# Three fp32r passes for layer 2 and part of layer 1 of the MLP at the end of a DLRM kernel

## The diff under test

The four fp32 products of every layer 2 bank, and the products of r1 and r2 in the second half's layer 1, become three fp32r passes each. The operands are split into a high half (ScalarE, a copy to fp32r) and a low half (VectorE, the value less its high half). The halves of wt2, of two thirds of wt1 and of h1 are laid over the buffers of W1, those of r1 and r2 over x1's. ScalarE writes relu(h1 + b) as the high half; VectorE computes the biased value again into a scratch buffer, and subtracts the high half in a second operation. ScalarE does the split of wt1 between the third and the fourth bank of the first half. The h1 buffer now holds one half of the samples, so the second half's first write waits for layer 2 of the first. In the second half's layer 1 the fp32 product with r3 comes last.

```diff
@@ -85,6 +85,7 @@
 L1_BANKS = ((6, 0, 1, 2), (3, 4, 0, 1))
 L2_BANKS = ((6, 2), (3, 4))
 L3_BANKS = (7, 2)
+HIGH_LOW = ((0, 0), (1, 0), (0, 1))
 
 SAMPLES = P // GROUPS
 FOUR = P // SAMPLES
@@ -169,7 +170,11 @@
         terms_flat = terms[:, :, :, :].rearrange("p a t g -> p (a t g)")
         w0_a, w0_b = (terms_flat[0:KR, i * KT * G:(i + 1) * KT * G] for i in range(2))
 
-        h1 = terms_flat[:, 0:2 * H1 // P * 512].rearrange("p (h c n) -> p h c n", h=2, c=H1 // P)
+        w1_parts = (w1_high, w1_low)
+        h1_hl = [w[:, 0:2048].rearrange("p (c n) -> p c n", n=512) for w in w1_parts]
+        wt2_hl = [w[:, 2048:3072].rearrange("p (k n) -> p k n", n=H2) for w in w1_parts]
+        wt1_hl = [w[:, 3072:4096].rearrange("p (k n) -> p k n", n=H1) for w in w1_parts]
+        r_hl = [x1_high, x1_low]
         h2 = prods[:, 0:2 * H2 // P, :].rearrange("p (h c) n -> p h c n", h=2)
         y_row = x0_cols[0:1, 0:B]
 
@@ -224,7 +229,13 @@
         s_wdl = sem("dense_weights_low")
         s_w1p = sem("w1_in_psum")
         s_h1 = sem("h1_summed")
-        s_h1e = sem("h1_stored")
+        s_h1e = sem("h1_high_ready")
+        s_h1f = sem("h1_biased")
+        s_h1l = sem("h1_low_ready")
+        s_wth = sem("mlp_weight_highs_ready")
+        s_wtl = sem("mlp_weight_lows_ready")
+        s_rh = sem("r_highs_ready")
+        s_rl = sem("r_lows_ready")
         s_h2 = sem("h2_summed")
         s_h2e = sem("h2_stored")
         s_out = sem("y_summed")
@@ -571,7 +582,14 @@
             def layer1(h):
 
                 cols = slice(h * 512, (h + 1) * 512)
-                terms1 = [(wt1[:, k, :], x) for k, x in enumerate((r1, r2, r3))] + [(wt1_stack, dense_t)]
+                if h == 0:
+                    terms1 = [(wt1[:, k, :], x[:, cols]) for k, x in enumerate((r1, r2, r3))]
+                    terms1.append((wt1_stack, dense_t[:, cols]))
+                else:
+                    pe.wait_ge(s_wtl, 2)
+                    terms1 = [(wt1_hl[i][:, k, :], r_hl[j][:, k, :]) for k in range(2) for i, j in HIGH_LOW]
+                    terms1.append((wt1_stack, dense_t[:, cols]))
+                    terms1.append((wt1[:, 2, :], r3[:, cols]))
                 for c, bank in enumerate(L1_BANKS[h]):
                     if h == 0 and bank < RING:
                         pe.wait_ge(s_ya, NBATCH * STEPS * NA + CREDIT_A)
@@ -579,18 +597,22 @@
                     for k, (w, x) in enumerate(terms1):
                         if w is wt1_stack:
                             pe.wait_ge(s_wdl, 1)
-                        mm = nc.tensor.matmul(ps[:, bank, :], w[:, c * P:(c + 1) * P], x[:, cols],
+                        if h == 1 and c == 0 and k in (0, 3):
+                            pe.wait_ge(s_rl, (0, 3).index(k) + 1)
+                        mm = nc.tensor.matmul(ps[:, bank, :], w[:, c * P:(c + 1) * P], x,
                                               start=(k == 0), stop=(k == len(terms1) - 1))
                     mm.then_inc(s_h1, 1)
 
             def layer2(h):
 
+                pe.wait_ge(s_wtl, 1)
                 for c, bank in enumerate(L2_BANKS[h]):
                     for k in range(H1 // P):
                         if c == 0:
-                            pe.wait_ge(s_h1e, 4 * h + k + 1)
-                        mm = nc.tensor.matmul(ps[:, bank, :], wt2[:, k, c * P:(c + 1) * P],
-                                              h1[:, h, k, :], start=(k == 0), stop=(k == H1 // P - 1))
+                            pe.wait_ge(s_h1l, 4 * h + k + 1)
+                        for n, (i, j) in enumerate(HIGH_LOW):
+                            mm = nc.tensor.matmul(ps[:, bank, :], wt2_hl[i][:, k, c * P:(c + 1) * P], h1_hl[j][:, k, :],
+                                                  start=(k + n == 0), stop=(k == H1 // P - 1 and n == 2))
                     mm.then_inc(s_h2, 1)
 
             def layer3(h):
@@ -683,10 +705,13 @@
                                      ps[:, S3_BANK, 0:TB * FX].rearrange("p (b f) -> p f b", f=FX),
                                      ACT.Copy).then_inc(s_s3e, 1)
 
-            def store_r(bt):
+            def store_r(bt, split=False):
 
                 act.wait_ge(s_s3e, bt * STEPS + STEPS + CREDIT_S3E)
                 nc.scalar.activation(r2[:, bt * BATCH:(bt + 1) * BATCH], s3[:, F, :], ACT.Copy).then_inc(s_r, 1)
+                if split:
+                    act.wait_ge(s_r, 2 * bt + CREDIT_R + 1)
+                    split_r_high(1)
                 act.wait_ge(s_l3, bt + 1)
                 nc.scalar.activation(r3[:, bt * BATCH:(bt + 1) * BATCH], ps[:, S3_BANK, R3_AT:R3_AT + BATCH],
                                      ACT.Copy).then_inc(s_r, 1)
@@ -738,11 +763,23 @@
                 if u == STEPS + 1:
                     store_r(bt)
 
-            def store_h1(h):
-                for c, bank in enumerate(L1_BANKS[h]):
+            def store_h1(h, banks=range(H1 // P)):
+                for c in banks:
+                    bank = L1_BANKS[h][c]
                     act.wait_ge(s_h1, 4 * h + c + 1)
-                    nc.scalar.activation(h1[:, h, c, :], ps[:, bank, :], ACT.Relu,
+                    if h == 1 and c == 0:
+                        act.wait_ge(s_h2, 2)
+                    nc.scalar.activation(h1_hl[0][:, c, :], ps[:, bank, :], ACT.Relu,
                                          bias=bt1[:, c:c + 1]).then_inc(s_h1e, 1)
+
+            def split_weights(i):
+                high, w = ((wt2_hl[0], wt2), (wt1_hl[0], wt1))[i]
+                act.wait_ge(s_y, NBATCH * STEPS * BANKS)
+                act.wait_ge(s_top, TOP_LOADS)
+                nc.scalar.activation(high, w[:, 0:high.shape[1], :], ACT.Copy).then_inc(s_wth, 1)
+
+            def split_r_high(k):
+                nc.scalar.activation(r_hl[0][:, k, :], (r1, r2)[k][:, 512:1024], ACT.Copy).then_inc(s_rh, 1)
 
             def store_h2(h):
                 for c, bank in enumerate(L2_BANKS[h]):
@@ -762,10 +799,15 @@
             def tail(bt):
                 store_s3(bt, STEPS)
                 split_dense_weights()
-                store_h1(0)
+                split_weights(0)
+                store_h1(0, range(3))
+                split_weights(1)
+                act.wait_ge(s_r1, NGROUP)
+                split_r_high(0)
+                store_h1(0, range(3, 4))
                 store_s3(bt, STEPS + 1)
                 store_h2(0)
-                store_r(bt)
+                store_r(bt, True)
                 store_y(0)
                 store_h1(1)
                 store_h2(1)
@@ -870,10 +912,40 @@
                     if front and now == SPLIT_X1:
                         split_x1(gf, j)
 
+            def split_weights_low(i):
+                dve.wait_ge(s_wth, i + 1)
+                (high, low), w = ((wt2_hl, wt2), (wt1_hl, wt1))[i]
+                nc.vector.tensor_tensor(low, w[:, 0:low.shape[1], :], high.bitcast(F32), ALU.subtract).then_inc(s_wtl, 1)
+
+            def split_r_low(k):
+                dve.wait_ge(s_rh, k + 1)
+                nc.vector.tensor_tensor(r_hl[1][:, k, :], (r1, r2)[k][:, 512:1024], r_hl[0][:, k, :].bitcast(F32),
+                                        ALU.subtract).then_inc(s_rl, 1)
+
+            def split_h1_low(h, banks):
+                for c in banks:
+                    n = 4 * h + c
+                    dve.wait_ge(s_h1e, n + 1)
+                    if n >= 2:
+                        dve.wait_ge(s_h1l, n - 1)
+                    biased = prods[:, 4 + c % 2, :]
+                    nc.vector.tensor_scalar(biased, ps[:, L1_BANKS[h][c], :], bt1[:, c:c + 1], 0.0, ALU.add, ALU.max) \
+                        .then_inc(s_h1f, 1)
+                    dve.wait_ge(s_h1f, n + 1)
+                    nc.vector.tensor_tensor(h1_hl[1][:, c, :], biased, h1_hl[0][:, c, :].bitcast(F32),
+                                            ALU.subtract).then_inc(s_h1l, 1)
+
             def tail(bt):
                 low = wt1_stack[64:96, :]
                 dve.wait_ge(s_wdh, 1)
                 nc.vector.tensor_tensor(low, wt1_dense[64:96, :], low.bitcast(F32), ALU.subtract).then_inc(s_wdl, 1)
+                split_weights_low(0)
+                split_h1_low(0, range(2))
+                split_weights_low(1)
+                split_h1_low(0, range(2, 4))
+                for k in range(2):
+                    split_r_low(k)
+                split_h1_low(1, range(4))
 
             prologue_then_batches(dve, step, prologue, tail)
```

## The program it belongs to

```python
e = jnp.stack([tbl_0[ids[:, 0]], ..., tbl_38[ids[:, 38]]], axis=1)   # 1024 x 39 x 16
x0 = xk = e
for W in (f0, f1, f2):                          # three CIN layers of 128
    z = jnp.einsum('bfd,bgd->bfgd', x0, xk).reshape(b, f * g, d)
    cur = jnp.einsum('bpd,pm->bmd', z, W)
    outs.append(cur); xk = cur
z = jnp.sum(jnp.concatenate(outs, axis=1), axis=-1)                  # 1024 x 384
h = jnp.concatenate([z, dense_ctx], axis=1)                          # 1024 x 400
h = jnp.maximum(h @ W_top1 + b_top1, 0.0)                            # 512
h = jnp.maximum(h @ W_top2 + b_top2, 0.0)                            # 256
y = h @ W_top3
```

## Baseline

| engine | busy us | share of the span |
|---|---|---|
| TensorE, products (PE) | 1247.0 | 97% |
| TensorE, weight loads (PEld) | 963.6 | 75% |
| VectorE (DVE) | 1038.5 | 81% |
| ScalarE (ACT) | 751.1 | 59% |
| GpSimd (POOL) | 951.5 | 74% |

### One profiled run, no edit

One profiled execution on the slowest core, in us unless ns is written; L12 is line 12 of the kernel. 1 busy time (PEld: TensorE's weight loads), 2 busy tenths in 40 slices (PEclk: granted clock), 3 DMA queues, 4 the chain that ended last, 5 costly groups with the idle time before them and its releaser, 6 DMA issues.

```text
span 1280.3 us, 19891 instructions
## 1 busy us (share of the span) xinstructions
PE 1247.0 (97%) x5493; PEld 963.6 (75%) x5493; DVE 1038.5 (81%) x3346; ACT 751.1 (59%) x2422; POOL 951.5 (74%) x844
## 2 busy tenths in 40 slices
PE   1999999999999999999999999999999999999999
PEld 0677778777787778777787777877787777877765
DVE  4789896898868996889969888699978898788830
ACT  4456664666646665666646666466656666466641
POOL 6578886788868886788868888588867888675640
PEclk9999999999999999999999999999999999999999
DMA  7632222122212221122221222222221222111000
GB/s 174 180 102 61 66 69 61 45 54 68 62 57 69 68 60 40 50 61 68 69 54 38 68 61 66 61 68 61 53 48 51 66 69 68 47 44 50 1 1 1
DMA packets 121764, 78.69 MB, mean 61 GB/s; under 512 B 77436, under 2 KB 89826, under 8 KB 121652
## 3 DMA queue, kind: packets, MB, share of 16 engines
q1 hardware_dynamic: 107418, 73.69, 20.4%
q0 software_dynamic: 10240, 2.64, 2.4%
q10 hardware_dynamic: 3994, 1.09, 0.4%
HBM read 18.50 MB, written 2.63 MB: 16 GB/s over the span
## 4 chain that ended last, share of the span: by engine, by line
PE 97%; DMA 1%; POOL 1%; issue 0%; ACTq 0%; ACT 0%; DVE 0%; SPq 0%
PE ps L499 23%; PE ps L503 22%; PE ps L500 22%; PE ps L479 14%; PE ps L526 6%; PE ps L515 5%; PE ps L582 2%; PE ps L592 1%; PE ps L462 1%; POOL x_in L393 1%; DMA x_in<-in_tables,row_at 0%; PE ps L599 0%; ACTq L272 0%; DMA x_rows<-x_in 0%; DMA ids_now<-in_ids 0%
## 5 line engine op out<-in xcount | busy, mean ns | idle before, releaser
L823 DVE SCALAR_TENSOR_TENSOR terms<-ps,x_scal,terms 128x128 f32<-128x128 f32 x2944 | 805.7, 341 | 158.4 <-ACT terms L670 94.5
L670 ACT ACTIVATE terms<-ps,x_scal 128x128 f32<-128x128 f32 x2048 | 585.3, 369 | 370.4 <-PE ps L503 363.6
L417 POOL TENSOR_TENSOR terms<-terms 128x1024 f32<-128x1024 f32 (+2 forms) x384 | 577.4, 1504 | 178.5 <-DVE terms L823 156.3
L499 PE MATMUL ps<-w_high,x_high 128*128 128x512 f32 (+1 forms) x1280 | 581.7, 454 | 2.9 <-DVE x_low L801 2.9
L503 PE MATMUL ps<-w_high,x_low 128*128 128x512 f32 (+1 forms) x1280 | 496.1, 388 | 0.0
L500 PE MATMUL ps<-w_low,x_high 128*128 128x512 f32 (+1 forms) x1280 | 494.3, 386 | 0.0
L393 POOL DMA_INDIRECT x_in<-in_tables,row_at x320 | 305.2, 954 | 81.5 <-issue 65.1
L499 PEld LDWEIGHTS ps<-w_high,x_high 128*128 128x128 f32 x1280 | 240.6, 188 | 82.9 <-issue 20.6
L500 PEld LDWEIGHTS ps<-w_low,x_high 128*128 128x128 f32 x1280 | 241.1, 188 | 77.8 <-issue 29.8
L503 PEld LDWEIGHTS ps<-w_high,x_low 128*128 128x128 f32 x1280 | 240.1, 188 | 50.5
L479 PE MATMUL ps<-prods,w 117*128 117x512 f32 x262 | 136.1, 604 | 5.2 <-DVE prods L789 5.0
(11 more groups left out here) (48 smaller groups left out, 412.7 us busy)
## 6 DMA issues: line engine op xcount, KB each, us to landing
prods<-x_cols SPq DMA_DIRECT2D x189, 234.0 KB
x_cols<-x_rows SPq DMA_DIRECT2D x96, 78.0 KB
x_first<-x_cols SPq DMA_DIRECT2D x95, 78.0 KB
x_in<-in_tables,row_at POOLq DMA_INDIRECT x320
x_diag<-x_scal SPq DMA_DIRECT2D x256, 9.8 KB
x_rows<-x_in SPq DMA_DIRECT2D x32, 80.0 KB
s<-in_f SPq DMA_DIRECT2D x3, 832.0 KB, 11.6
wt<-in_W_top SPq DMA_DIRECT2D x1, 768.0 KB
```

Source lines behind the costliest of these rows:

```text
L417: nc.gpsimd.tensor_tensor(t[:, 0:n], t[:, 0:n], t[:, n:2 * n], ALU.add).then_inc(s_tree, 1)
L499: nc.tensor.matmul(y, x1_high[:, par, at:at + P], high, start=True, stop=False)
L670: op = nc.scalar.activation(terms[:, u % 2, FB * ACT_BANKS.index(q) + i, :], ps[:, (BANKS * u + q) % RING, i * G:(i + 1) * G], ACT.Copy, s ...
L823: nc.vector.scalar_tensor_tensor(out=acc, in0=y, scalar=x0, in1=acc, op0=ALU.mult, op1=ALU.add).then_inc(s_mac, 1)
```

## Measured

The kernel needs nearly the same time, 0.22% less.

The changed kernel takes 1279.5 us (median of 12 runs, 1278.37 to 1282.0), the kernel before 1282.26 us (12 runs, 1281.44 to 1284.96). The ratio is 0.9978, with a 95% interval of 0.9971 to 0.9986: 2.8 us less. The difference is clear of zero; the ratio lies just beyond 0.2%, and its interval reaches to both sides of 0.2%.

What follows compares the result with a forecast made beforehand. TensorE was taken to bound the tail, running without idle from 1228.69 us. 4.1 - 1.0 - 0.6 = 2.5 us less, adjusted slightly for wake-ups and a possibly quick biased copy, gave 1278.9 us, range 1277.7 to 1280.3.

Steps and rivals of the forecast that it cites:

- The gain on TensorE: Layer 2 and the second half's layer 1: 24 products at 0.17 us less each, 4.1 us less on TensorE.
- Layer 1 of the second half was to keep its 1.4 us: Second half's layer 1: its 1.4 us gain stays, since a bank's 2.46 us cover VectorE's 1.4 us.
- In the first half 1.0 us was to be lost: First half's layer 2: TensorE waits for the fourth h1 tile, losing near 1 us of the 1.4 us.
- In the second half 0.6 us was to be lost: Second half's layer 2: last h1 tile ready after 2.4 us against 2.06 us of other work; 0.6 us lost of 1.4.
- the restart: Layer 2 of each half: TensorE starts after a wait only once weights load, 0.24 us in the first half.
- The lost part: Layer 2 of both halves: waits for h1 take 1.0 and 0.6 us off the TensorE gain.
- The feared case: Each half: the h1 chain holds TensorE up by over 2 us, 1281.9 us; strongest way to not faster, no separate chance.

## Looking back

### Why the prediction was right, and which terms were off

The forecast was 1278.9 us, 2.5 us less by its sum and rounded up; measured were 1279.5 us and 2.8 us less (ratio 0.9978, 0.9971 to 0.9986). The main cause is that TensorE, which never idled in the tail before, spends less time on 24 products. An fp32 product of 512 columns is two instructions 0.43 us apart, 0.86 us; its three fp32r passes start 0.23 us apart, 0.69 us. With both parts of the change the tail went from 49.49 to 46.57 us; with layer 2 alone in three passes it is 47.85 us, with layer 1 of the second half alone 48.15 us. The gains of the parts, 1.64 and 1.34 us, make 2.98 us together.

The Trainium skill ("FP8 and Floating Point Precision", section "TensorE Precision Notes") says that true fp32 goes through the array in four passes of high and low parts. The trace has an fp32 product as two instructions and so does not show four passes, but the size fits: by that count a pass would take 0.215 us, an estimate, near the 0.23 us of an fp32r pass. Three passes written by hand leave out low times low, and cost 0.69 us.

Step by step:

- The gain on TensorE was put at 4.1 us. It holds. Layer 2's 24 passes take 6.04 - 0.54 = 5.50 us where no wait is left (the run in which the weight split came after the fourth tile; 0.54 us is the x_diag product, 1239.94 to 1240.48 us in the kernel before), against 6.87 us for eight fp32 products before: 1.37 us for each half. Layer 1's part is 1.34 us, by the run with layer 1 alone in three passes. Together 4.08 us.
- Layer 1 of the second half was to keep its 1.4 us, with VectorE hidden behind each bank. It did, with 1.34 us.
- In the first half 1.0 us was to be lost, because ScalarE and VectorE split 1024 columns of layer 1's weights before VectorE can take the last two h1 tiles. The mechanism is right, the size was too large. Lost were 0.65 us: with that split moved behind the fourth tile, the stretch from the x_diag product to cin3 fell from 6.69 to 6.04 us. The chain of waits of the changed kernel shows it, from the left: start us, us, what.

```profile
1240.41 1.06 ACT w_high L779
...
1241.49 0.03 DVE w_low L918
1241.52 1.11 issue
1242.63 0.75 DVE prods L932
...
1244.02 0.75 DVE prods L932
...
1244.80 0.70 DVE w_low L935
```

  The "issue" of 1.11 us is no wait: VectorE's subtraction of the weights, from 1241.49 us, lasts 1.23 us. The fourth low half was ready at 1245.50 us (1244.80 + 0.70), 1245.50 - 1242.43 = 3.07 us after the start of the x_diag product. The forecast had 1243.25 - 1239.94 = 3.31 us, 0.24 us more. Most of that is ScalarE's split of the weights, which ended at 1241.47 us, 0.96 us ahead of the x_diag product, where the forecast had 0.79 us. VectorE's work behind it took 4.03 us where the forecast had 4.10 us.
- In the second half 0.6 us was to be lost, because the last tile needs ScalarE and two VectorE operations in a row, 2.4 us, against 2.06 us of other passes. Lost were 0.49 us: with the passes on the low half moved last, layer 2 fell from 6.52 to 6.03 us. The chain of the changed kernel there has no gap over 0.04 us:

```profile
1269.92 0.70 ACT w_high L772
...
1270.64 0.76 DVE prods L932
...
1271.43 0.70 DVE w_low L935
```

- The mis-sized term common to both halves is the restart. The forecast added 0.24 us for a weight load after each wait. The trace has TensorE's first pass start 0.04 us after the low half is written, and the next 0.35 us later (1272.17 to 1272.52) where 0.23 is usual: 0.12 us more. A restart thus costs about 0.16 us in all, 0.08 us less than forecast. In the second half this is nearly the whole error: 2.4 + 0.24 - 2.06 = 0.58 us were forecast, and 0.49 us lost.
- The idle stretches in the rows, 0.34 and 0.20 us, are smaller than the losses, since they count from a pass's modelled end, 0.39 us after its start, where the next pass is due after 0.23 us. With these 0.16 us and the 0.12 us of the restart they come to 0.62 and 0.48 us, against 0.65 and 0.49 us lost.
- The lost part was put at 1.6 us, and was 0.65 + 0.49 = 1.14 us. That is why the tail fell by 2.92 us and not by 2.5 us. The final figure, rounded up to 2.7 us below the 1281.62 us of the first three runs, came near the measured difference of 2.8 us partly by luck: the rounding made up for losses that were put too high. The 0.6 us by which the time itself was missed is in the level: the kernel before measured 1282.26 us over more runs.
- The feared case, over 2 us of waiting in each half because the two engines queue behind their splits, did not come. The longest idle stretch that the rows give TensorE in layer 2 is 0.34 us.

### What to carry to other kernels

Replace an fp32 product by three fp32r passes where TensorE never waits, and count its gain by the distance between starts; here 0.17 us for each product of 512 columns. The low half adds two VectorE operations between ScalarE's result and the next layer, so order the passes such that those on the low half come last, and move every split that is needed later behind the last tile that is needed now. Each of these two moves alone brought back more than half of the 1.14 us that the change left (0.99 and 0.65 us); the two together were not run. Where the run times of small parts have overlapping intervals, compare the length of the stage in the traces. Layer 1 of the first half, which no edit touched, took 11.25 or 11.26 us in all six of them.

### What the runs showed of the hardware that was not expected

VectorE's subtraction over 1024 columns with both operands in SBUF took 3.03 us while GpSimd summed its tree, and 1.23 us once GpSimd was idle:

```profile
1232.37 6.25 POOL L428 TENSOR_TENSOR terms<-terms 128x1024 f32<-128x1024 f32 x3 [2.16 <-DVE terms L865]
...
1233.32 3.03 DVE L918 TENSOR_TENSOR w_low<-wt,w_high 128x1024 fp32r<-128x1024 f32 x1 [0.27 <-ACT w_high L779]
...
1241.49 1.23 DVE L918 TENSOR_TENSOR w_low<-wt,w_high 128x1024 fp32r<-128x1024 f32 x1 [1.79 <-ACT w_high L779]
```

The two subtracted different weights, so this pair alone does not show the cause; the low halves of h1, the same operation on the same buffers, took 0.99 us over 512 columns with GpSimd busy (1237.04 us), and 0.69 us afterwards (1243.41 us). The price is thus not one factor. GpSimd was slowed as well: its three additions took 6.25 us, 5.92 us in the run that made no low halves of h1, and 5.04 us before the change. The biased copy that reads its tensor from PSUM took 0.74 us both with GpSimd busy and without. By the Trainium skill ("GPSIMD Engine Reference", section "Specifications") GpSimd shares its SBUF interfaces with VectorE and is in contention with its instructions that have two SBUF inputs; the trace agrees. It cost no time here: VectorE stood idle for 1.79 us before its second split, and GpSimd's result was there at 1239.14 us, 3.3 us before TensorE reached it.

The profiled execution of the changed kernel began its tail at 1231.18 us, the other five traces (the kernel before and the four experiments) at 1228.34 to 1229.24 us. The difference lies near 86 us, where a transfer came late, VectorE stood still for 3.68 us and TensorE for 1.83 us. TensorE then resumed with passes 0.24 us apart, and from 89.19 us they started 0.43 us apart:

```profile
85.97 0.69 DVE L831 TENSOR_TENSOR prods<-prods,ps 117x512 f32<-117x512 f32 x1 [3.68 <-DMA prods<-x_cols]
...
87.75 0.50 PE L510 MATMUL ps<-w_high,x_high 128*128 128x512 f32 x1 [1.83 <-DVE terms L865]
...
90.05 0.63 PE L511 MATMUL ps<-w_low,x_high 128*128 128x512 f32 x1
...
90.47 0.63 PE L514 MATMUL ps<-w_high,x_low 128*128 128x512 f32 x1
```

The windows of that execution (busy us by engine, then the granted clock, DMA share, GB/s):

```profile
89.20:92.00 2.80, 2.80 (x8) 2.25 (x7) 2.79 (x12) 0.18 (x1) 1.22 (x2) 0.50 0.41 108
...
94.00:100.00 6.00, 6.00 (x29) 4.93 (x28) 5.85 (x17) 4.32 (x15) 5.30 (x6) 1.00 0.31 83
```

The granted clock was 0.50 from 89.2 to 92 us, its level of 1.2 GHz; from 92.18 us the passes are 0.24 us apart again, and the window from 94 us has 1.00. So after an idle stretch of 1.83 us and 1.4 us of work at the full clock came some 3 us at half of it. The same program without that idle stretch was not traced, and what made the transfer late is open; but the traces of the four edits, whose code is the same there, have a mean granted clock of 1.000. Of the twelve runs of the changed kernel two have a mean granted clock of 0.999, and they are the longest (1282.0 and 1281.69 us); the other ten have 1.000 and took 1278.37 to 1280.52 us.
